# Products that nobody reads, put between early first looks and ahead of a projection

**Profiler page.** One profiled execution on the slowest core, in us unless ns is written; L12 is line 12 of the kernel. 1 busy time (PEld: TensorE's weight loads), 2 busy tenths in 40 slices (PEclk: granted clock), 3 DMA queues, 4 the chain that ended last, 5 costly groups with the idle time before them and its releaser, 6 DMA issues.

```text
span 1059.4 us, 20929 instructions
## 1 busy us (share of the span) xinstructions
PE 972.7 (92%) x7863; PEld 668.7 (63%) x7888; DVE 745.6 (70%) x1867; ACT 572.0 (54%) x1166; POOL 394.4 (37%) x259
## 2 busy tenths in 40 slices
PE   4999789999999999999988879999999999999897
PEld 3787633433443344688777657777777777777776
DVE  7856966888888883454666756777776777777655
ACT  6443413566666667544454545565655555565354
POOL 3010130045324540000244046565656555566254
PEclk9999978999999999999989999999999999999999
DMA  4020543255423502021010000000000000000001
GB/s 110 1 83 2 164 85 60 55 90 97 88 61 76 98 22 72 1 88 73 1 41 1 0 2 1 2 2 2 2 2 2 2 1 2 1 1 2 1 1 41
DMA packets 25373, 37.93 MB, mean 36 GB/s; under 512 B 3096, under 2 KB 21192, under 8 KB 23752
## 3 DMA queue, kind: packets, MB, share of 16 engines
q1 hardware_dynamic: 25272, 36.59, 14.6%
HBM read 30.53 MB, written 5.85 MB: 34 GB/s over the span
## 4 chain that ended last, share of the span: by engine, by line
PE 32%; DVE 8%; issue 5%; ACT 3%; POOL 2%; ACTq 0%; DVEq 0%; POOLq 0%
PE bank L1132 14%; PE pair L1572 7%; PE bank L1620 3%; PE bank L1608 3%; DVE mx L2007 3%; PE bank L1244 2%; POOL P L850 2%; ACT QH L858 1%; DVE xn L1732 1%; ACT P L1053 1%; PE bank L1162 1%; DVE hL L1790 1%; DVE stats L1722 1%; DVE CT L2049 0%; DVE hf L1784 0%
## 5 line engine op out<-in xcount | busy, mean ns | idle before, releaser
L850 POOL TENSOR_SCALAR P<-P,rec 128x1024 f32<-128x1024 f32 (+7 forms) x128 | 220.4, 1726 | 176.8 <-DVE rec L2032 176.8
L979 ACT ACTIVATE PT<-bank 128x512 f32<-128x512 f32 (+2 forms) x320 | 154.4, 559 | 109.0 <-PE bank L1383 90.8
L1870 DVE CUSTOM_DVE_ANT_0 bank<-bank,stripS 128x128 f32<-128x128 f32 (+1 forms) x224 | 129.9, 604 | 28.1 <-PE bank L1307 27.0
L1572 PE MATMUL pair<-KH,QH 128*128 128x512 f16 (+3 forms) x576 | 116.1, 329 | 16.4 <-ACT P L1053 13.8
L1053 ACT ACTIVATE P<-pair,nm 128x1024 f32<-128x1024 f32 (+7 forms) x128 | 95.5, 747 | 55.8 <-DVE nm L2011 55.7
L1620 PE MATMUL bank<-PT,VH 128*128 128x128 f16 x1728 | 117.2, 219 | 0.0
L1307 PE MATMUL bank<-KT,QT 96*128 96x512 bf16 (+2 forms) x336 | 103.0, 331 | 10.3 <-DVE MX L1870 8.4
L1620 PEld LDWEIGHTS bank<-PT,VH 128*128 128x128 f16 x1728 | 107.1, 98 | 2.7
L2040 DVE TENSOR_TENSOR PT<-bank,PT 128x384 f16<-128x384 f32 (+1 forms) x192 | 99.7, 547 | 11.3 <-ACT PT L858 11.3
L1784 DVE TENSOR_TENSOR hf<-sil,bank 128x512 f32<-128x512 f32 x64 | 43.9, 686 | 85.7 <-PE bank L1132 56.5
L2007 DVE TENSOR_REDUCE mx<-pair 128x1 f32<-128x1024 f32 (+7 forms) x128 | 95.7, 748 | 10.7 <-PE pair L1574 10.7
(11 more groups left out here) (188 smaller groups left out, 1942.5 us busy)
## 6 DMA issues: line engine op xcount, KB each, us to landing
KT<-qk_dram SPq DMA_DIRECT2D x21, 192.0 KB
stripS<-band_rows SPq DMA_DIRECT2D x28, 128.0 KB, 2.2
qk_dram<-parts SPq DMA_DIRECT2D x12, 256.0 KB, 2.2
stripT<-seq_dram SPq DMA_DIRECT2D x27, 88.0 KB, 8.7
q_raw<-w_gu SPq DMA_DIRECT2D x4, 512.0 KB, 10.7
w_raw<-w_dense SPq DMA_DIRECT2D x2, 1024.0 KB, 6.5
w_raw<-w_q SPq DMA_DIRECT2D x2, 1024.0 KB, 4.9
QT<-qk_dram SPq DMA_DIRECT2D x14, 128.0 KB
```

Source lines behind the costliest of these rows:

```text
L850: pool.tensor_scalar(rows, rows, rec1[:, m % 4:m % 4 + 1], None, ALU.mult).then_inc(s["pn"], 1)
L979: act.activation(PT[:, n % 4, hs[0]:hs[-1] + 1, 0:ni], src, ACT.Exp).then_inc(s["s2_exp"], 1)
L1572: ins = pe.matmul(out, QH1[:, h % 2, l, P * ib:P * (ib + 1)], KH1[:, r, h // (H1 // GR), HALF * c:HALF * c + nj], start=(i == 0), stop=(i ...
L1870: dve.tensor_tensor_reduce(out, out, stripS[:, h, HALF - nj:HALF], 1.0, LOWEST, ALU.add, ALU.max, mx).then_inc(s["s1_max"], 1)
```

**Starting point.**

| what | value |
|---|---|
| time, median of 3 runs | 1053.94 us (1052.57 to 1057.13) |
| profiled execution, its own time | 1061.46 us |
| its span | 1059.4 us |
| TensorE / VectorE / ScalarE / GpSimd busy | 92% / 70% / 54% / 37% |
| granted TensorE clock, mean | 0.981 |
| from 155 to 160 and 160 to 165 us: TensorE busy; VectorE busy; clock | 4.83 and 5.00 us; 2.60 and 2.18 us; 0.50 and 0.50 |
| from 165 to 170 us: clock | 0.91 |
| 12 products of `keep_clock` from 137.48 us on | 3.06 us |
| TensorE's wait before the second projection, at 115.18 us | 3.50 us |

**Computes.**

```python
q = (hidden_states @ Wq.T).reshape(B, S, H, D)
k = (hidden_states @ Wk.T).reshape(B, S, H, D)
v = (hidden_states @ Wv.T).reshape(B, S, H, D)
...
q = _apply_rope(q, cos, sin)
k = _apply_rope(k, cos, sin)
...
scores = jnp.einsum('bhid,bhjd->bhij', q, k) * scale
...
scores = scores + bias[None]
scores = jnp.where(causal[None, None], scores, -jnp.inf)
off = softmax_offset[None, :, None]
m = jnp.maximum(jnp.max(scores, axis=-1), off)
p = jnp.exp(scores - m[..., None])
denom = jnp.sum(p, axis=-1) + jnp.exp(off - m)
out = jnp.einsum('bhij,bhjd->bhid', p, v) / denom[..., None]
```

**Modification.** Ten unread products stand behind the turning of the second half's tokens, ahead of the wait for their split and of the projection. Four stand behind each of the early pairs 9, 11 and 13. They use banks 0 and 5 and, like the older ones, weights that are in SBUF already.

```diff
                 project(1, 1).then_inc(s["qk_mm"], 1)
                 project_v(0)
                 norm_half(1, 1)
+                keep_clock(pair[0][:, 0:HALF], 10)
                 pe.wait_ge(s["ln_lo"], 4 * TR_OF_SUB[1] + 4)
                 for u in (2, 3):
                     project(u, 0)
...
                 maxima(0, 0)
                 for n in range(8, EARLY_PAIRS):
                     look1_pair(n)
+                    if n % 2:
+                        keep_clock(bank[5], 4)
                 first_units()
```

**Effect.** Change in run time: -0.36%.

| | before | after |
|---|---|---|
| time, median of 20 executions each | 1058.87 us (1052.57 to 1064.64) | 1054.52 us (1049.82 to 1058.71) |
| ratio | | 0.9964, 95% interval 0.9948 to 0.9981 |
| profiled execution, its own time | 1061.46 us | 1053.84 us |
| its span | 1059.4 us | 1051.9 us |
| its mean granted TensorE clock | 0.981 | 0.992 |

The change is 0.36% faster, and the absolute time lies just above the predicted range. The median of 1053.94 us from which the prediction started came from three executions of the kernel before; with twenty it is 1058.87 us. The granted clock of one kernel differs from execution to execution, and its time with it.

What follows compares the result with a forecast made beforehand. TensorE bounds the kernel (92% busy), through its granted clock; six steps of about 1 us, perhaps 0.4 us product cost and 0.3 us from the projection were put at 6 us in all, giving 1048 us, between 1043.5 and 1054.

Steps and rivals of the forecast that it cites:

- main mechanism: From 145 us on, the half TensorE clock is the bound; new products in the waits avoid it, saving about 6 us.
- What the half clock costs: First units from 145 us on: six steps remain, about 1 us lost in each, 6 us together.
- six steps of two pairs: From 145 us on, two early pairs with second looks between: 3.48 us at half clock, about 2.5 us at full.
- VectorE's reductions set the pace at full clock: In the first units, the reason a step was taken as about 2.5 us at full clock instead of 2.34 us.
- perhaps 0.4 us: Cost of the unread products, about 0.25 us each: four fit into a wait, only the last four are partly exposed.
- The rival that the prediction named: First units: products run out near 148 us, clock falls anyhow; 1.5 us remain, 1052.5 us. No separate chance; within 0.5%: 0.43.
- The sentence that a TensorE as full as between 150 and 165 us had not brought the clock back: Support for a later clock fall in the first units: nearly as full a TensorE did not restore it; no separate size.
- the 1.3 us: Second projection: TensorE time the ten products restore, lying beside a VectorE busy for 5.00 of 5 us.
- 0.3 us: Second projection: the part of the restored 1.3 us that was counted as gain.

**Why the prediction was right in its main mechanism and wrong in its number.**

**The main cause.** The time falls because the products behind the early pairs 9, 11 and 13 keep TensorE's clock at its upper level through the first units of attention (the first second looks, which alternate with the last early pairs). In both traces of the kernel before the clock falls near 145 us and stands at 0.50 (1.2 GHz) from 150 to 165 us; in both traces of the change it stands at 1.00 (2.4 GHz) there. With these products alone, without the ten ahead of the projection, the kernel took 1052.98 us, a ratio of 0.9946 (0.9927 to 0.9964) to the kernel before; with the ten alone 1059.53 us, 1.0010 (0.9984 to 1.0036).

**What the half clock costs: the sum a little small, its reason not as foreseen.** The prediction put it at 6 us: six steps of two pairs, 3.48 us each at half clock and about 2.5 us at full. The first product that waits for the moved maxima started at 175.13 and 174.84 us before and at 167.71 us after, where nothing else disturbed the change: 7.1 us earlier than the second of these. The six steps sum to the same: from 145.47 to 166.91 us before they took 21.44 us, from 146.58 to 160.91 us after 14.33 us. But they are not alike. Four took 2.33 to 2.40 us after; what they lost at half clock was between 0.6 and 1.5 us, and the fifth, which has the first products with the values in it (1.94 us before, 1.06 after), lost 2.4 us. That VectorE's reductions set the pace at full clock is not what the trace shows: in these steps VectorE, which once worked for 3.96 us without a break, otherwise waited for TensorE before each reduction or two, up to 1.03 us, and TensorE's own waits were 0.38 and 0.17 us, both for ScalarE. The new products themselves were to cost perhaps 0.4 us and cost nothing: at full clock the way from the older fill behind the eighth pair to the moved maxima was 30.51 us without them (138.71 to 169.22) and 30.48 us with them (138.63 to 169.11).

**The number it was taken from: the failed step.** The prediction took the full cost of the half clock, read from a trace of an execution of 1061.46 us, off a median of 1053.94 us. These belong to different executions. Of 62 executions of the kernel before that were run with the experiments, 9 had a mean granted clock of 0.989 or more and took 1052.65 to 1055.01 us; the other 53 had 0.976 to 0.986 and took 1056.35 to 1064.71 us. Two of the three first times (1052.57 and 1053.94 us) lie at the level of the nine, where there is little to gain; with 9 of 62 there, that was chance. The median of twenty was 1058.87 us, and 6 us less would have been 1052.9. The table of before showed the mismatch: its profiled execution was 7.5 us above the median. No execution of the kernel before at the higher clock was traced; that it lacks the long half clock is concluded from the clock and from the kernel with the ten alone, whose two traces show both cases: first units at 1.00 in an execution of 1053.86 us, at 0.50 in one of 1056.70 us. The latter had a mean clock of 0.987 although it lost the clock nowhere else behind 180 us until its last 10 us, so the eight of the nine at 0.991 or more leave, as an estimate, no room for the long half clock; the one at 0.989 (1055.01 us) may have had it.

**Why the medians gain less than 7 us.** The change alters how often the clock falls there. With the products behind the pairs, in whole or in part, 49 of 54 executions had a clock of 0.989 or more, against 9 of 62 without; the other five (0.985 to 0.987) were not traced, and where they lost the clock is open. Later falls add to the scatter: from the wait for the maxima to the end the trace with none between 180 us and its last 10 us took 878.4 us, the others, with falls behind 520 us, 881.1 to 884.4 us. The spread is as large as the gain itself. The falls stand near the same places (520 to 550, 600 to 620 and 985 to 1005 us), but not all of them in each trace, and both traces of the kernel before have one that no other has (0.68 and 0.71 between 545 and 550 us). These two traces are also of executions 2.6 and 2.3 us above their medians. So one trace against one trace (7.5 us) says more than the medians bear out. How the medians' 4.35 us is made up is not shown. The whole change gave 0.9964 (0.9948 to 0.9981) and, repeated, 0.9951 (0.9930 to 0.9972); 6 us would be 0.9943, which only the second interval holds.

**The rival that the prediction named did not come true.** It feared that the clock would fall in the first units anyhow once the products ran out. It did not in any of the four traces with them: 1.00 until 165 us, although the last product had run out by 149 us. The sentence that a TensorE as full as between 150 and 165 us had not brought the clock back was true and no evidence: a clock that had not yet fallen held with TensorE busy for 4.46 to 4.56 of 5 us between 150 and 155 us, while at half clock 5.00 of 5 us there did not raise it. Nor are the products always needed: one trace without them, with the ten alone, kept the clock too.

**How much is needed: less than I thought.** I believed that the work in the waits counts. With one product instead of four behind each of the three pairs, TensorE still waited 0.90, 0.84 and 0.74 us for VectorE in steps of 2.34 us, and the time was 1053.07 us, a ratio of 0.9951 (0.9934 to 0.9968), no different from four. The same kind of product put ahead of the projection did nothing for this stretch. What it is about one product in these places that suffices, its work or that it breaks the wait, stays open.

**The ten ahead of the projection: the 1.3 us were not kept, as the prediction mostly assumed.** They raise the projection's clock from 0.69 to 1.00, and the products that follow it start at 123.44 instead of 124.98 us. But the fill before the fourth pair starts at 131.31 us instead of 131.52, since it waits for ScalarE's copy of the values, which stands behind the rotation of queries and keys: the wait grew from 0.96 to 1.38 us. The prediction counted 0.3 us; the start came 0.2 us earlier, and the trace was 0.2 us ahead before the ten already. What it missed is a price: in three of the four traces with the ten the clock fell about these longer waits (0.66, 0.66 and 0.76 between 130 and 135 us), in none of the four without them, and the eight older products behind that wait then took 3.50, 3.40 and 2.99 us instead of 2.11. In the two traces of the whole change the wait for the maxima ended at 169.11 us with this fall and at 167.71 without it. So the half clock moved from a place where VectorE hides it to one where nothing does. That this costs the median something (1054.52 and 1053.91 us with the ten, 1052.98 without) lies inside the intervals and is not shown.

**A fall that comes by chance.** Of the two levels the Trainium skill (TensorE: Matmul & The Clock Gate, section "What's actually happening") says that the moment of the switch shifts from run to run, since the observation does not begin with the kernel. The traces agree that it shifts: with the ten alone the same program lost the clock for the first units in one execution and not in the other, 7.2 us apart at the wait for the maxima; whether that is the reason no run shows. The section "A second HAM failure mode: psum-queue depth-cycling" tells of a kernel in which short idle times between groups of matmuls that cycle through PSUM banks make the clock swing; the early pairs here, two pairs of banks and waits of 1.18 and 1.08 us, are such a case.

**What to carry to other kernels.**

Before a cost read from a trace is taken off a median, see whether the traced execution lies near that median; if the clock can fall by chance, ask for more executions and count how many have it low. In this kernel a stretch of TensorE with short regular waits just before dense work was the place for a product that nobody reads, and one did as well as four; try the smallest number first. Raising the clock ahead of the projection, where another engine sets the end, gave nothing here (1.0010, 0.9984 to 1.0036), and let TensorE run ahead into a longer wait, about which the clock fell in three of four traces.

**What the hardware showed that was not expected.**

Once lost, the clock stayed at 0.50 until about 165 us although TensorE was busy for 4.83 to 5.00 of each 5 us from 150 us on; the same work that began at full clock stayed there with 4.46 to 5.00 of 5 us. The second projection of the same trace, with TensorE no busier (4.82 of 5 us from 115 us on), had the full clock back after some 3 us: its products took 0.63 us at 117.05 and 0.39 us at 118.22. In the first units it came back behind the first products with the values: those began at 162.32 us, and second looks of one size took 0.61 us at 164.19 and 0.39 us at 166.03. With the ten alone they began at 163.91 us, and the same looks took 0.61 us at 165.78 and 0.39 us at 167.32. Whether these products brought it back no run shows. The same kernel on the same chip had between 0.976 and 0.992 of the full clock in its executions, 1052.65 to 1064.71 us, with nothing changed but the execution.
